# Slot attention's scores taken from the raw slots, with the norm's factor applied when they leave PSUM

### What is the reference?

```python
for _ in range(NUM_ITERS):
    sn = rmsnorm(slots, slot_norm_w)
    q_proj = sn @ Wq.T
    scores = jnp.einsum('bkd,bmd->bkm', q_proj, k_proj) * SCALE
    attn = jax.nn.softmax(scores, axis=-2)
    attn = attn / (jnp.sum(attn, axis=-1, keepdims=True) + EPS)
    updates = jnp.einsum('bkm,bmd->bkd', attn, v_proj)
    slots = gru_cell(updates, slots, gru_wih, gru_whh, gru_bih, gru_bhh)
```

### What does the change do?

The slots lie as `hT` (features x tokens). Before, they were turned to tokens x features, each token was scaled there (`sn`), `sn` was turned back (`snT`), copied out of PSUM, and multiplied with `kq`. Now `hT` is multiplied with `kq` at once, with the tokens on the rows (128 tokens x 77), the factor of each token is the scale of the activation that brings this out of PSUM (`s_qk`), and that is turned to 77 x 128, where the softmax goes on as before. The slots are still turned for the sum of squares, now in the same step as the product; the steps of S are cut anew and the last turn of the slots is a step behind the third round. The lists of steps of PE, ACT, POOL and DVE are rewritten throughout; two of their lines are shown.

```diff
--- before.py
+++ after.py
@@ -58,7 +58,7 @@
 
 
 SIGNALS = {
-    "tokensT_psum": "A.xnT_ps:3 S.snT_ps:3 B.xnT_ps:2 C.xnT_ps:2",
+    "tokensT_psum": "A.xnT_ps:3 S.qk_ps:3 B.xnT_ps:2 C.xnT_ps:2",
     "scores_psum": f"A.s_ps:{2 * GB} S.sc_ps:3 B.s_ps:{2 * GB} C.s_ps:{GB}",
     "probsT_psum": f"A.pt_ps:{2 * GB} S.anT_ps:3 B.pt_ps:{2 * GB} C.pt_ps:{GB} C.fwT_ps:1",
     "heads_psum": f"A.pv_ps:{GB} B.o_ps:{2 * GB} C.o_ps:{GB}",
@@ -67,7 +67,7 @@
                      f"B.q_ps:{H1} B.vw_ps:{2 * GB} C.xq_ps:1 C.xy_ps:1 C.fg_ps:1 C.fb_ps:1 C.ff_ps:{2 * GB}",
     "slot_attnT_psum": "S.at_ps:3",
     "slots_psum_sumsT_psum": f"S.hp_ps:3 C.rt_ps:{GB}",
-    "tokensT_ready": "A.xnT_r:3 S.snT_r:3 B.xnT_r:2 C.xnT_r:2",
+    "tokensT_ready": "A.xnT_r:3 B.xnT_r:2 C.xnT_r:2",
     "probs_ready": f"A.p_r:{2 * GB} S.e_r:3 B.p_r:{2 * GB} C.p_r:{GB} C.fe_r:1",
     "probsT_ready": f"A.pt_r:{2 * GB} S.anT_r:3 B.pt_r:{2 * GB} C.pt_r:{GB} C.fwT_r:1",
     "products_out_act": f"A.qT_r:1 A.oT_r:{GB} A.css_r:1 A.cnT_r:1 A.vw_r:{GB} C.xk_r:1 C.xv_r:1 B.mt_r:1 B.relu_r:{NJ} B.v_r:1 B.vw_r:{2 * GB} C.xq_r:1 C.fz_r:{GB}",
@@ -105,29 +105,29 @@
 ORDER = {
     "pe": (
...
-        "acbddcadbbcbcabaddadcdbacbbdcbddaadacbbdbdbdccdcaabbaabddacdaccbccbdbbcddbdbdd"
...
+        "bcdabdbdbccadcbaacbbdbadddcbbabadacddcdcbababddadccacbabdadcbddcccddcc"
...
@@ -292,6 +292,7 @@
 
             ch.hT, ch.sn, ch.snT = part(128, GT), part(128, GB, D), ch.xin
             ch.oT, ch.vaug = ch.hT, ch.sn.rearrange("p b (j d) -> p b j d", d=32)
+            ch.s_qk = ch.snT.rearrange("p b t -> p (b t)")[:, 0:GM].rearrange("p (b m) -> p b m", b=GB)
             ch.s_sq, ch.s_ve, ch.s_rs = cb("s_sq", [128, GB]), cb("s_ve", [128, GB]), cb("s_rs", [128, GB])
             ch.s_nm = cb("s_nm", [MC, GB])
             ch.s_sum, ch.s_rsum = cb("s_sum", [MC, GB]), cb("s_rsum", [MC, GB])
@@ -520,17 +521,22 @@
                     yield
                     if t == 0:
 
+                        pe.wait_ge(*A["kq_r"].at(1))
+                        pe.wait_ge(*A["xnT_r"].at(3))
                         pe.wait_ge(*C["vbd_r"].at(len(VT)))
+                    else:
+                        pe.wait_ge(*S["h_r"].at(u))
+                    for b in range(GB):
+                        last = mm(ch.PS[:, 1, b * MC:b * MC + MC], ch.hT[:, b * T:b * T + T], ch.kq[:, b, :], start=True, stop=True)
+                    last.then_inc(S["qk_ps"].sem, 1)
+                    if t > 0:
+                        for b in range(GB):
+                            last = tp(ch.PS[:, 0, b * T:b * T + T], ch.hT[:, b * T:b * T + T], ident)
+                        last.then_inc(S["hp_ps"].sem, 1)
+                    yield
                     pe.wait_ge(*S["sn_r"].at(u + 1))
                     for b in range(GB):
-                        last = tp(ch.PS[:, 1, b * T:b * T + T], ch.sn[:, b, :], ident)
-                    last.then_inc(S["snT_ps"].sem, 1)
-                    yield
-                    if t == 0:
-                        pe.wait_ge(*A["kq_r"].at(1))
-                    pe.wait_ge(*S["snT_r"].at(u + 1))
-                    for b in range(GB):
-                        last = mm(ch.PS[0:MC, 0, b * T:b * T + T], ch.kq[:, b, :], ch.snT[:, b, :], start=True, stop=True)
+                        last = tp(ch.PS[0:MC, 0, b * T:b * T + T], ch.s_qk[:, b, :], ident)
                     last.then_inc(S["sc_ps"].sem, 1)
                     yield
                     pe.wait_ge(*S["at_r"].at(u + 1))
@@ -542,8 +548,6 @@
                     for b in range(GB):
                         last = tp(ch.PS[0:MC, 0, b * T:b * T + T], ch.s_an[:, b, :], ident)
                     last.then_inc(S["anT_ps"].sem, 1)
-                    if t == 0:
-                        pe.wait_ge(*A["xnT_r"].at(3))
 
                     mm(ch.PS[:, 1, 0:GT], whh[:, 256:384], ch.hT[:], start=True, stop=True).then_inc(S["g_ps"].sem, 1)
                     yield
@@ -562,16 +566,16 @@
                             last = mm(ch.PS[:, bank, b * T:b * T + T], ch.vw[:, b, 128 * k:128 * k + 128], ch.s_anT[:, b, :],
                                       start=(k == 2), stop=True, skip_group_check=True)
                         last.then_inc(S["g_ps"].sem, 1)
-                    yield
-                    pe.wait_ge(*S["h_r"].at(u + 1))
-                    for b in range(GB):
-                        last = tp(ch.PS[:, 0, b * T:b * T + T], ch.hT[:, b * T:b * T + T], ident)
-                    last.then_inc(S["hp_ps"].sem, 1)
 
 
                 def thread_s():
                     for t in range(3):
                         yield from s_round(t)
+                    yield
+                    pe.wait_ge(*S["h_r"].at(3))
+                    for b in range(GB):
+                        last = tp(ch.PS[:, 0, b * T:b * T + T], ch.hT[:, b * T:b * T + T], ident)
+                    last.then_inc(S["hp_ps"].sem, 1)
 
 
                 def b_norm_T(u):
@@ -945,16 +949,11 @@
                         last = f(ch.s_junk[:, b, :], src, ACT.Square, accum_out=ch.s_sq[:, b:b + 1])
                     last.then_inc(S["sq_r"].sem, 1)
                     yield
+                    act.wait_ge(*S["qk_ps"].at(u + 1))
                     act.wait_ge(*S["srs_r"].at(u + 1))
-                    if t == 0:
-                        act.wait_ge(*A["xnT_ps"].at(3))
-                    for b in range(GB):
-                        src = ch.sn[:, b, :] if t == 0 else ch.PS[:, 0, b * T:b * T + T]
-                        last = f(ch.sn[:, b, :], src, ACT.Identity, scale=ch.s_rs[:, b:b + 1])
+                    for b in range(GB):
+                        last = f(ch.s_qk[:, b, :], ch.PS[:, 1, b * MC:b * MC + MC], ACT.Identity, scale=ch.s_rs[:, b:b + 1])
                     last.then_inc(S["sn_r"].sem, 1)
-                    yield
-                    act.wait_ge(*S["snT_ps"].at(u + 1))
-                    f(ch.snT[:].rearrange("p b t -> p (b t)"), ch.PS[:, 1, 0:GT], ACT.Copy).then_inc(S["snT_r"].sem, 1)
                     yield
                     act.wait_ge(*S["ex_r"].at(u + 1))
                     for b in range(GB):
```

More of the change, by code:

```diff
@@ L107 @@
     "pe": (
[L108 to L111, removed]
-        "acbddcadbbcbcabaddadcdbacbbdcbddaadacbbdbdbdccdcaabbaabddacdaccbccbdbbcddbdbdd"
+        "aaaabbccbaawbbadcdabadacbadcabcdbaabadcbdacbcdcdacabbdacbbdaaccdccbbdabdaadaccdbbcaabdadbacdcbbabcad"
@@ L113 @@
+        "dccbcabcbdadcdbcdacdbcaddbadcbdbcbadcccdabddadcbaadcbaabdcbbbcadcccdadbdadcbaadcbaabdcbcdbbadcddbaac"
+        "daaabcbaabdbbabbabddbadcddaaadababdccadcbbbcaccbdccababddcdbbcaacdccdbaddbdaabacbadabcbacacbdbcacaab"
+        "abaaddaccbbcdbccbbcddccdbddccabcdacdbdacdcabdbcbdcdcdbdabcacbdcbbdabcdcaacdabbdcbdaabaccadcddadccaca"
+        "bcdabdbdbccadcbaacbbdbadddcbbabadacddcdcbababddadccacbabdadcbddcccddcc"
     ),
     "act": (
-        "waababcaacdbbabcaacdwcbwwaabcbaccaddbdbcbcdcbawddcwwddbdaadcabbaadaaaccbbbcddabcbbacdcacbddbcdddaacb"
@@ L116 @@
-        "cadacadbbdabbccabccadcbdadbcdbdcabacadadcadbbdbbaccbaccadcdbadbdcdbcaacbdacadadbbdbccbcccabddaddadaa"
-        "caaacccacccaccaacccdbdbbbdbdddddddddbbbbbbbaaddaaaaaaabbacaddcabccbccbccbadcbdabccbddadcacbbcddcacba"
-        "bdacbdaccdbcabaadacdbcbbdbcddcdabbdbadbddcacbadbacdcbcdbdbd"
+        "waabcbaaabdacdabbacabaacbadcddwcbcbdawbbcbdcaaccwcdbdawddwwdacabbaaabdccbbabcbdadccbccdbacdbdacddadc"
+        "bbadabdbccabcacdcdabddbdcaabcadcdbababdbccabcacdcdadbdbdcabcadacdbaadbcbbdbcddcdaadcaabaabbabcabbbad"
@@ L119 @@
+        "dbaadaddbbdcbdbcdccccddcdccdaccabcbaaaadcbcbdbaababbccbdaadccbbddccddcbbadbccadadbcbcaadcdadabcacabb"
+        "bdcdacbcacababdbdddccbdaddbacdcbadbcdacadbcdcdc"
     ),
     "pool": (
-        "abcadaabcbbccdddabacabdcbacdadbbccddabcdabcdacaacacdbcacbddddbbbadbacacbadccbdbdacbdaaaaccccbbddbbdd"
+        "abcabadbcdcadaabdcbacbbdcaacdbdbccddabcdabcdabadabaacbdbbcdcdacdcbdcabcbdabacdcdbadcaaabbabbddccddcc"
     ),
     "dve": (
-        "aawawwwabbbcwbcdcdadcwwawdwaabbcbbacccbdaadwawcwdbdbccbcaaaaadawbdbdabababdacwcbacwccbbacbdbdadbcdcd"
@@ L125 @@
[L125 to L129, removed]
@@ L130 @@
-        "bbdcdbdcdcacccdcccccacbababababbbbdbdbdabdbdcdadadadadddcccbccbbbcbdcbcccdddbdbdbbbddddd"
+        "aaawwabwwbbcwccbacddabdaawdbbbcdaacdwacwawcdbdbbaaaaacbawdccaaaacabbdbdbbawbdacwccbcbcbabwcwwbdddcdb"
+        "cdcacbdacaabaddcddcdabcaadbabadabcdbcccbbbdbcbddcdcaacccadabaddbddadbbcbcaccaabcdaadabdcddbbcdbbbacc"
+        "adcccaaadbdbdabddcbcbaccaabcdadaadbcddbbcdbbbaccadcccddaadaddbabaababbababbdbdabdddabaabcddacbdacdaa"
+        "dbccdaacdccababaaabcbbbcacbdbbdbcbaacabdcbaadaddcabcdbddbccacdbabaaccabaababbbbabbcbbcddddadddbcaddb"
@@ L131 @@
+        "aadacbdccaacbacbcbcdccdacdccdbdcddcdcbcdbccdcabccdcacddcadacdbccdbdababdcbdabbccdccbcddabbdbacabcadd"
+        "abbbbbdcabcccaaaadadcddbcbdaaccccacdaddddbadbcacbacbcbabacdbdacbdbdababdcbadabdacbdbadabacbabababadb"
+        "acbabababdadcddcccdcabdddddacdcdcdadcdcdbcabcdacccbacbcaaadbababbbbcdddddccccddddcdccccc"
     ),
```

(8 more changed lines are left out.)

### What did one profiled run look like?

How to read it: one execution, slowest core, us unless ns; L and a number is a source line. 1 busy time by engine, 2 the same in 40 slices (tenths; PEclk the granted TensorE clock), 3 DMA queues, 4 the chain that set the end, 5 groups by cost and what they waited for, 6 DMA issues and landing times.

```text
span 311.4 us, 5827 instructions; the slowest of 8 cores (307.0 to 311.4 us)
## 1 busy us (share of the span) xinstructions
PE 281.0 (90%) x1938; PEld 220.9 (71%) x1938; DVE 237.9 (76%) x930; ACT 194.4 (62%) x652; POOL 87.4 (28%) x120
## 2 busy tenths in 40 slices
PE   0699998899898988999999999999999998877994
PEld 0465454466896977899999997986799876545441
DVE  3865857867877777999745996975357698999985
ACT  1159998478889897586652115345779583654543
POOL 0455302465211011158342100201113123002344
PEclk9999999799999999999999999999999999999999
DMA  6993000000000000000000000000000000000001
GB/s 130 271 354 113 0 0 2 0 1 4 0 2 0 1 3 0 2 1 2 0 2 0 3 0 3 0 2 0 0 3 0 3 0 2 1 0 2 1 17 51
DMA packets 3941, 7.61 MB, mean 24 GB/s; under 512 B 447, under 2 KB 2555, under 8 KB 3784
## 3 DMA queue, kind: packets, MB, share of 16 engines
q1 hardware_dynamic: 3480, 6.15, 6.5%
q10 hardware_dynamic: 432, 1.10, 1.5%
HBM read 6.72 MB, written 0.52 MB: 23 GB/s over the span
## 4 chain that ended last, share of the span: by engine, by line
PE 66%; DVE 17%; ACT 9%; DMA 3%; issue 2%; POOL 2%; SPq 0%; DVEq 0%
PE PM L627 9%; PE PM L667 5%; PE PM L655 4%; PE PM L589 4%; PE PM L590 4%; PE PM L591 4%; PE PM L687 4%; PE PM L562 4%; DMA m_h<-in_x_dram 3%; PE PM L559 3%; PE PM L822 2%; PE PM L448 2%; ACT b_p L889 2%; PE PM L679 2%; DVE xn L1310 2%
## 5 line engine op out<-in xcount | busy, mean ns | idle before, releaser
L627 PE MATMUL PM<-wdn,m_h 128*128 128x128 f32 x256 | 31.1, 275 | 0.0
L627 PEld LDWEIGHTS PM<-wdn,m_h 128*128 128x128 f32 x256 | 30.0, 192 | 0.5 <-issue 0.5
L1030 ACT ACTIVATE b_p<-PM,b_nm 128x128 f32<-128x128 f32 x64 | 22.7, 379 | 12.2 <-DVE b_nm L1506 12.1
L1004 ACT ACTIVATE m_h<-PM 128x512 f32<-128x512 f32 x32 | 18.9, 597 | 9.6 <-PE PM L591 8.4
L1479 DVE SCALAR_TENSOR_TENSOR xc<-PM,m_w,xc 128x128 f32<-128x128 f32 x56 | 19.1, 346 | 6.0 <-PE PM L627 4.8
L1209 POOL TENSOR_TENSOR m_h<-m_h 128x512 f32<-128x512 f32 x16 | 17.8, 1124 | 16.4 <-ACT m_h L1004 16.4
L562 PEld LDWEIGHTS PM<-m_h 77*128 77x128 f32 x144 | 20.5, 191 | 1.4
L1219 POOL TENSOR_TENSOR b_p<-b_p,b_rs 128x512 f32<-128x512 f32 x8 | 8.3, 1040 | 47.0 <-DVE b_rs L1515 47.0
L562 PE MATMUL PM<-m_h 77*128 77x128 f32 x144 | 21.5, 276 | 0.0
L889 ACT ACTIVATE b_p<-PM,a_nm 128x128 f32<-128x128 f32 x64 | 18.8, 482 | 4.0 <-DVE a_nm L1346 4.0
L1506 DVE TENSOR_REDUCE b_nm<-PM 128x4 f32<-128x512 f32 x16 | 11.0, 689 | 11.1 <-PE PM L667 11.1
(11 more groups left out here) (295 smaller groups left out, 875.3 us busy)
## 6 DMA issues: line engine op xcount, KB each, us to landing
staging<-in_L_ffn_w_up_dram SPq DMA_DIRECT2D x2, 512.0 KB
wdn<-in_L_ffn_w_down_dram SPq DMA_DIRECT2D x1, 1024.0 KB
m_h<-in_x_dram SPq DMA_DIRECT2D x4, 128.0 KB, 9.4
staging<-in_L_attn_Wq_dram SPq DMA_DIRECT2D x1, 512.0 KB
wo<-in_L_attn_Wo_dram SPq DMA_DIRECT2D x1, 512.0 KB
fw<-in_L_ffn_expert_w_dram SPq DMA_DIRECT2D x1, 512.0 KB
out_dram<-xc SPq DMA_DIRECT2D x4, 128.0 KB, 1.7
b_p<-in_fused_dram ACTq DMA_DIRECT2D x1, 448.0 KB, 7.9
```

The costliest lines, as they stand in the source:

```text
L627: last = mm(ch.PB[:, f, (e % 4) * 128:(e % 4) * 128 + 128], ch.m_h[:, 2 * e + k, b * T:b * T + T], wdn[:, 2 * e + k, :], start=(k == 0), s ...
L1004: f(ch.m_hj[:, j, :], ch.PB[:, j % 2, :], ACT.Relu).then_inc(B["relu_r"].sem, 1)
L1030: last = f(ch.b_p[:, j, :], ch.PB[:, h, i * T:i * T + T], ACT.Exp, bias=ch.b_nm[:, j:j + 1], accum_out=ch.b_sum[:, j:j + 1])
```

### How fast was the old version?

| what | before |
|---|---|
| time, median of 3 runs (lowest, highest) | 314.57 us (314.53, 315.36) |
| span of the profiled execution, slowest core | 311.4 us |
| spans of the 8 cores | 307.0 to 311.4 us |
| PE, busy | 281.0 us (90%), 1938 matmuls |
| DVE, busy | 237.9 us (76%), 930 |
| ACT, busy | 194.4 us (62%), 652 |
| POOL, busy | 87.4 us (28%), 120 |
| share of the chain that ended last | PE 66%, DVE 17%, ACT 9%, DMA 3%, issue 2%, POOL 2% |

### What did the forecast say?

The prediction took PE and ACT together to limit the rounds of slot attention. ACT's 0.9 to 1.5 us and about 1.5 us of PE's own work gave 314.57 - 2.7 = 311.9 us, range 308.0 to 315.5 us.

### What happened to the run time?

The edit cost 0.81% of the run time.

| what | before | after |
|---|---|---|
| time, median | 314.55 us (6 runs, 312.78 to 315.36) | 316.85 us (6 runs, 316.24 to 317.91) |
| ratio, with its 95% interval | | 1.0081 (1.0049 to 1.0114) |
| span of the slowest core | 311.4 us | 314.8 us |
| mean granted clock of the 8 cores | 0.988 to 0.999 | 0.967 to 0.981, one at 0.995 |

What follows compares the result with a forecast made beforehand.

Steps and rivals of the forecast that it cites:

- limited by PE and ACT: Rounds of slot attention: at 90 to 100 us ACT is busy for 9.24 of 10 us, PE for 8.74.
- the shorter work of ACT: Slot attention: ACT loses 4.6 us of copies and has shorter scalings; a fifth to a third of 4.6, 0.9 to 1.5 us, won.
- a chain's way from the factor to the scores: Slot attention, one chain: shorter by the turn (0.44 us), the copy and some of the product, which now runs beside the squares.
- PE's own work: Slot attention products: 77 columns for 128, some 40 ns less for each of 48 instructions; about 1.5 us taken as won.
- should reach the end: PE is busy for all 40.00 us from 160 to 200 us, so what is won before that shortens the whole time.
- The way to the other side: Rewritten lists make PE wait 5 us more at start, end or where slot attention meets the experts: 316.9 us; slower 0.16.

### Why was the prediction wrong?

**Main cause.** The change made the kernel slower because PE's clock is halved in the last stage. With the new order of steps PE stands idle three times, for 0.69, 0.83 and up to 0.80 us, within some 5 us between 270 and 277 us; on seven of eight cores the granted clock fell from 1.00 to 0.50 behind or around the second or the third of these waits, and stayed there for 10 to 20 us (a cut, below). One core of the same execution kept its clock and ended at 308.5 us, the others at 310.6 to 314.8 us. With six unread products put into just these waits the changed kernel took 311.5 us in place of 316.9 us; with the same six products in the expert layer instead, 318.3 us beside 317.4 us of the changed kernel, and the cut remained.

**What stays open.** That it is the new order of steps that brings these waits is read from the trace: of two kernels meant to show it, the kernel before with its last stage in the new order took 346.6 us, and the new lists with the old scores took 350.7 us, both too slow for other reasons to tell. It also stays open why these waits bring a cut on some cores and not on others: the core without one had the same three waits, and the kernel before, with waits of 0.86, 0.29, 0.75 and 0.47 us within 6 us on its slowest core, was cut there for 3.4 us on only two cores of eight.

**What the prediction had of this.** It said that the rounds of slot attention were limited by PE and ACT, and that PE's idle time there would fall. It did: from 70 to 130 us PE was busy for 54.8 us before and for 58.7 us after, each on the slowest core, so 3.8 us of work more fit in, where 0.9 to 1.5 us had been put down for the shorter work of ACT. The shorter way to the scores did not bring this by itself. With the new scores and the old lists, thinned to fit, the kernel took 318.2 us beside 315.5 us, and PE was busy for only 53.5 us of those 60 us on a core that kept its clock. Its cores at a mean clock of 0.992 or more were also 2.0 us longer than those of the kernel before. So the gain in these rounds needs the new lists, and the prediction counted the lists as a risk alone. Whether lists made anew for the old scores would have gained as much was not measured: the kernel of 350.7 us, with the old steps put back into the new lists, shows nothing of it.

One reading in the prediction was wrong, with little effect on its sum. It said that a chain's way from the factor to the scores gets shorter by the turn (0.44 us), the copy and some of the product. The turn stays, with 77 columns now, and it is the copy and the whole product that fall out of that way.

**The term that was mis-sized.** About 1.5 us were to come from PE's own work, since the products move 77 columns in place of 128. They took 265 ns each in place of 274 ns. From the start of the four instructions of two products to the step behind them it is 0.40 to 0.43 us, where it was 0.43 to 0.44 us when nothing was waited for. That is some 0.03 us for each of 12 rounds, an estimate of 0.4 us in all, and not 1.5 us. With the slots as weights each product loads 128 columns of weights (191 ns), where `kq` as weights had 77 (147 ns). The Trainium skill's page "TensorE: Matmul & The Clock Gate" says in "LDWEIGHTS (loading the stationary operand)" that a load's time goes by the columns of the stationary operand, and in "Back-to-back issue gap" that the spacing of matmuls is set by load and product together. The trace agrees with the first, 147 ns at 77 columns and 191 ns at 128; with the second it agrees in that shortening the moving side by 51 columns and lengthening the weights by as many left the spacing nearly alike.

**The step that failed.** The prediction said of what is won in the rounds of slot attention that it "should reach the end", argued from a stretch from 160 to 200 us in which PE is busy throughout. Two things took it away. First, the last stage is not limited by PE: the last product of the second attention layer came at 254.5 us on the core without a cut, 4.6 us earlier than on the same core before (259.1 us), but from there to the end it took 54.0 us in place of 50.9 us, with DVE busy for 29.6 of the 30 us from 250 to 280 us (27.8 us before). So 1.5 us were left of 4.6 us; that DVE is what held the rest back is read from these rows and was not tested. Second, and larger, waiting for DVE thinned PE's work there, and the clock went down, as it hardly did once the waits were filled. With its clock halved PE falls behind: the products of the last experts took up to 1222 ns each in place of 592 ns, and a cut of 17 us cost one core 6.3 us against its neighbour.

**The way to the other side.** The prediction named one at 316.9 us, new lists that make PE wait 5 us more, and 316.85 us was measured. The number is right by luck and the way is not: PE's three waits came to 2.3 us together, and most of the loss came from the clock that followed them.

### What carries over to other kernels?

Look at the granted clock of each core before anything else, and compare a core that kept it with one that did not: if both ran the same instructions, the difference is the price of the clock and not of the change. A stage in which PE waits for another engine is not free to become thinner for PE, even by fractions of a microsecond at a time; a few products that nobody reads, in a bank that nobody uses at the time, can be worth more than they cost (here six of them saved 5.3 us). And when the metric is the slowest core, count how many cores are cut before and after: one is enough to set the time. When operands trade places in a product, cost both sides, the columns that move and the columns that are loaded.

### What did the runs show of the hardware?

- The clock fell to 1.2 GHz although no idle time of PE just before was longer than 0.83 us, and it stayed there for 10 to 20 us while PE was busy for 4.2 to 5.0 of every 5 us (core 6). The kernel before had 4.3 us of idle time in all from 250 to 280 us on its slowest core and kept its clock there. So the sum of the idle time does not tell whether a cut comes, and neither does the size of single waits, as its waits there were up to 0.86 us long. The Trainium skill's page "TensorE: Matmul & The Clock Gate" says in "A second HAM failure mode: psum-queue depth-cycling" that frequent short idles between groups of matmuls can take the clock down and up again; the trace agrees with that on seven cores, with 0.69, 0.83 and up to 0.80 us, and on the eighth the same idle times left the clock at 1.00.
- The same program on the same execution was cut on seven cores and not on the eighth, and the cuts lasted about 10 us on one core and 20 us on another. In the profiled execution of the kernel before the cuts in the last stage were about 3 us long and cost little: its core 6, with one of them near 285 us, had a span of 309.8 us beside 309.3 us of core 5 without. In its 15 timed runs 30 of 120 cores had a mean clock of 0.986 or less, and a mean span of 312.9 us beside 309.7 us of those at 0.992 or more.
- With the six unread products put into the three waits, two of eight cores of the profiled execution were cut from about 282 us on, which made its profiled execution 315.0 us beside the median of 311.5 us.
